# Expert results added to the token rows by accumulating scatters, with each row's share carried beside it

### Which function is being tuned?

```python
logits = flat_x @ Wr
top_vals, top_idx = jax.lax.top_k(logits, TOP_K)                  # TOP_K = 2 of 8
rw = jax.nn.softmax(top_vals.astype(jnp.float32), axis=-1).astype(x.dtype)
combine = jnp.sum(rw[..., None] * jax.nn.one_hot(top_idx, NUM_EXPERTS, dtype=x.dtype), axis=1)
g = jnp.einsum('nc,ech->neh', flat_x, Wg)                         # Wg, Wu: 8 x 128 x 512
u = jnp.einsum('nc,ech->neh', flat_x, Wu)
h = jax.nn.silu(g) * u
eo = jnp.einsum('neh,ehc->nec', h, Wd) * DEPTH_SCALE              # Wd: 8 x 512 x 128
out = jnp.einsum('ne,nec->nc', combine, eo)
...
x = _layernorm(x + _L0_ffn_ref(x, L0_ffn_Wr, L0_ffn_Wg, L0_ffn_Wu, L0_ffn_Wd), axis=-1)
x = _layernorm(x + _L1_attn_ref(x, L1_attn_W_hg, L1_attn_b_hg, L1_attn_W_out, L1_attn_b_out, L1_attn_h0), axis=-1)
```

### What was edited?

The rows that are dispatched get another column: besides the number of the token they carry the share of this pick, which ScalarE makes by a sigmoid of the difference of the two scores (`shares`). The array of results has one row for each token and begins as a copy of x, stored by SyncE in the feed-forward stage (`begin_sums`). VectorE scales each result by its share where it copies it out of PSUM, and the scatters add to the rows. Both picks of a token may be in following blocks, so a block's first scatter waits until both scatters of the block before have landed. The recurrence loads the finished sums.

```diff
+    def shares(self, act, G, q):
+        for j in range(2):
+            act.wait_ge(self.step[j], self.STEPS * G + 12)
+            lead = self.lead[:, bass.ds(2 * G + j, 1), :].rearrange("p g t -> p (g t)")
+            for k in range(2):
+                i = act.activation(self.sent_rows[k][q][j][:, :, D + 1], lead, ACT.Sigmoid, scale=1.0 if k else -1.0)
+            i.then_inc(self.shared, 1)
...
 # feed_forward, SyncE
+                def begin_sums(G):
+                    for j in range(2):
+                        g = 2 * G + j
+                        at = g * GC if isinstance(g, int) else sp.snap(g * GC)
+                        sp.wait_ge(kept, g + 1)
+                        sp.dma_start(mixed.rearrange("(p n) d -> p (n d)", p=P)[:, bass.ds(at, GC)],
+                                     core.X[:, bass.ds(at, GC)]).then_inc(begun, 16)
...
 # plan_blocks
-                act.activation(e2[:, :, :], router.lead[:, :, :], ACT.Exp).then_inc(e_ready, 1)
...
 # gated_experts, GpSimd
                 def give_back(G, u):
                     for t in range(2):
                         pool.wait_ge(y_ready, 2 * (UNROLL * G + u) + t + 1)
+                        if t == 0 and (u or again(G)):
+                            earlier = (G, u - 1) if u else (G - 1, UNROLL - 1)
+                            pool.wait_ge(stored[1 - u % 2], 32 * turn(*earlier, 2))
                         pool.sem_inc(storing, 1)
                         pool.indirect_dma_start(returned,
-                                                bass.IndirectOffsetOnAxis(ap=xs[u][:, t, D:DW].bitcast(U32), axis=0),
+                                                bass.IndirectOffsetOnAxis(ap=xs[u][:, t, D:D + 1].bitcast(U32), axis=0),
                                                 y[u % 2][:, t, :], None, bounds_check=returned.shape[0] - 1,
-                                                oob_is_err=False).then_inc(stored[u % 2], 16)
+                                                oob_is_err=False, compute_op=ALU.add).then_inc(stored[u % 2], 16)
...
 # gated_experts, VectorE
-                        dve.tensor_copy(y[u % 2][:, t, :], out_bank[t]).then_inc(y_ready, 1)
+                        dve.tensor_scalar(y[u % 2][:, t, :], out_bank[t], xs[u][:, t, D + 1:DW], DEPTH_SCALE, ALU.mult, ALU.mult)\
+                           .then_inc(y_ready, 1)
...
 # recurrence, SyncE and VectorE
-        sp.dma_start(self.rows[j][:, :, :], self.by_pick[:, :, bass.ds(at, GC)]).then_inc(self.got[j], 16)
+            sp.wait_ge(applied[j], G)
+        sp.dma_start(self.sum[j][:, :], self.rows_of[:, bass.ds(at, GC)]).then_inc(self.got[j], 16)
...
-                        if again(G):
-                            dve.wait_ge(mixed[j].applied, G)
-                        picks.add(dve, G, j)
-                        dve.wait_ge(picks.used, g + 1)
+                        dve.wait_ge(picks.got[j], 16 * (G + 1))
                         mixed[j].on_vector_first(dve, G, picks.sum[j])
...
-        first_out = nc.dram_tensor("first_out", (2 * B * S, D), F32, kind="Internal").ap()
+        first_out = nc.dram_tensor("first_out", (B * S, D), F32, kind="Internal").ap()
```

More of the change, by code:

```diff
@@ L42 @@
 NBLK = 2 * B * S // BLOCK + E
-DW = D + 1
+DW = D + 2
 DEPTH_SCALE = 12 ** -0.5
@@ L1363, in open @@
         self.sending = sem("sending")
-        self.copied_rows = sem("copied_rows")
+        self.copied_rows, self.shared = sem("copied_rows"), sem("shared")
         self.sent = [[sem(f"sent{q}{j}") for j in range(2)] for q in range(2)]
@@ L1544, in assign @@
                     dve.tensor_copy(self.sent_rows[k][q][j][:, :, D].bitcast(I32),
-                                    self.numbers[:, bass.ds(g, 1), k * TG:(k + 1) * TG].rearrange("p g t -> p (g t)"))
+                                    self.numbers[:, bass.ds(g, 1), 0:TG].rearrange("p g t -> p (g t)"))
             else:
@@ L1552, in send @@
         pool.wait_ge(self.placed, g + 1)
-        if self.carry and 1 in picks:
-            pool.wait_ge(self.copied_rows, g + 1)
+        if self.carry:
+            pool.wait_ge(self.shared, g + 1)
+            if 1 in picks:
+                pool.wait_ge(self.copied_rows, g + 1)
         pool.sem_inc(self.sending, 1)
@@ L1571, in all_sent, with feed_forward @@
                 pool.wait_ge(self.sent[q][j], 16 * 2 * TG * NG // 4)
-def feed_forward(core, name, router, dispatched):
+def feed_forward(core, name, router, dispatched, mixed):
     nc, dram = core.nc, core.dram
@@ L1601, in feed_forward @@
         h_copied, out_done, res_ready = sem("h_copied"), sem("out_done"), sem("res_ready")
+        kept, begun = sem("kept"), sem("begun")
         with nc.Block() as block:
@@ L1609, in _, with load @@
                 router.on_sync(sp)
-                load_groups(sp, core.Y, xs, x_loaded, x_turned)
+                def load(G):
+                    for j in range(2):
+                        at = sp.snap((2 * G + j) * GC)
+                        sp.wait_ge(x_turned, 2 * G + j - 1)
+                        sp.dma_start(xs[j][:, :], core.Y[:, bass.ds(at, GC)]).then_inc(x_loaded[j], 16)
+                def begin_sums(G):
+                    for j in range(2):
+                        g = 2 * G + j
[3 more added lines that the diff above has]
+                                     core.X[:, bass.ds(at, GC)]).then_inc(begun, 16)
+                for j in range(2):
+                    sp.dma_start(xs[j][:, :], core.Y[:, group(j)]).then_inc(x_loaded[j], 16)
+                load(1)
+                with sp.Fori(2, NG // 2) as G:
+                    load(G)
+                    begin_sums(G - 2)
+                begin_sums(NG // 2 - 2)
+                begin_sums(NG // 2 - 1)
+                sp.wait_ge(begun, 16 * NG)
             @block.gpsimd
@@ L1696, in body @@
                 def body(n, q):
-                    last = before(n, q)
+                    last, two_ago = before(n, q), (n - 1, q)
                     G = 2 * last[0] + last[1]
+                    if pair_exists(two_ago[0]):
+                        router.shares(act, 2 * two_ago[0] + q, q)
                     if pair_exists(n):
@@ L1714, in body @@
                             act.activation(core.X[:, group(2 * G + j)].rearrange("p (t d) -> p t d", d=D), first[j][:, :, 0:D],
-                                           ACT.Copy)
+                                           ACT.Copy).then_inc(kept, 1)
                 act.wait_ge(loaded, 64)
                 pair_bodies(act, body)
+                router.shares(act, NG // 2 - 1, 1)
             @block.vector
@@ L1759, in block_plan, with share_plan @@
     return {"block_expert": core.sb(name + "block_expert", [1, NBLK], I32, stack),
-            "block_row": core.sb(name + "block_row", [1, NBLK], I32, stack),
-            "share": core.sb(name + "share", [P, NG, 2, TG], F32, stack)}
+            "block_row": core.sb(name + "block_row", [1, NBLK], I32, stack)}
+def share_plan(core, name, stack):
+    return {"share": core.sb(name + "share", [P, NG, 2, TG], F32, stack)}
 def plan_blocks(core, name, router, plan, dispatched):
@@ L1781, in plan_blocks @@
         expert, row, offset = sb("expert", [1, NBLK]), sb("row", [1, NBLK]), sb("offset", [1, NBLK])
-        e2, total = sb("e2", [P, NG, TG]), sb("total", [P, NG, TG])
-        loaded, step, e_ready = sem("loaded"), sem("step"), sem("e_ready")
+        loaded, step = sem("loaded"), sem("step")
         tail_made, tail_ready, closed = sem("tail_made"), sem("tail_ready"), sem("closed")
@@ L1795, in _ @@
                 sp.wait_ge(closed, 16 * E)
-            @block.scalar
-            def _(act):
-                act.activation(e2[:, :, :], router.lead[:, :, :], ACT.Exp).then_inc(e_ready, 1)
             @block.vector
@@ L1846, in _ @@
                 dve.tensor_scalar(plan["block_expert"][:, :], expert[:, :], 1.0 / R, None, ALU.mult).then_inc(step, 1)
[L1849 to L1856, removed]
 def gated_experts(core, name, plan, dispatched, returned):
@@ L2050, in _, with __init__, load @@
                 results(BODIES - 1, UNROLL - 1)
[L2053 to L2063, removed]
+class Mixed:
+    def __init__(self, core, name, stack, returned):
+        self.rows_of = returned.rearrange("(p n) d -> p (n d)", p=P)
+        self.sum = [core.sb(name + f"sum{j}", [P, GC], stack=stack) for j in range(2)]
         self.got = [core.sem(name + f"got{j}") for j in range(2)]
-    def load(self, sp, G, j):
+    def load(self, sp, G, j, applied):
         g = 2 * G + j
@@ L2070, in load, with load_all @@
         if again(G):
-            sp.wait_ge(self.used, g - 1)
-        sp.dma_start(self.rows[j][:, :, :], self.by_pick[:, :, bass.ds(at, GC)]).then_inc(self.got[j], 16)
-    def load_all(self, sp):
+            sp.wait_ge(applied[j], G)
+        sp.dma_start(self.sum[j][:, :], self.rows_of[:, bass.ds(at, GC)]).then_inc(self.got[j], 16)
+    def load_all(self, sp, applied):
         for j in range(2):
-            self.load(sp, 0, j)
```

(10 more changed lines are left out.)

### What does the profiler show before the change?

How to read it: one execution, slowest core, us unless ns; L and a number is a source line. 1 busy time by engine, 2 the same in 40 slices (tenths; PEclk the granted TensorE clock), 3 DMA queues, 4 the chain that set the end, 5 groups by cost and what they waited for, 6 DMA issues and landing times. The chain is left out here.

```text
span 2403.5 us, 46002 instructions
## 1 busy us (share of the span) xinstructions
PE 1876.5 (78%) x15488; PEld 1406.1 (59%) x15488; DVE 1288.7 (54%) x4297; ACT 1016.7 (42%) x1767; POOL 629.0 (26%) x708
## 2 busy tenths in 40 slices
PE   6999996999997896867716999999466488872930
PEld 3767674677775675555515999999233355541620
DVE  4666665566665796455533333333698434441137
ACT  2555553555554353434411222222577355441213
POOL 0000000000000011266651333333122135555632
PEclk9999998999999897877757999999678788886975
DMA  3111110211110210111115666665210233201235
GB/s 129 41 31 35 37 28 27 58 37 43 44 39 25 69 63 24 50 50 40 44 33 157 192 189 193 190 190 152 77 53 18 78 89 88 79 19 29 67 93 153
DMA packets 157283, 183.42 MB, mean 76 GB/s; under 512 B 59898, under 2 KB 90214, under 8 KB 156923
## 3 DMA queue, kind: packets, MB, share of 16 engines
q1 hardware_dynamic: 140028, 157.79, 22.2%
q0 software_dynamic: 14848, 20.13, 2.6%
q10 hardware_dynamic: 2304, 4.20, 0.5%
HBM read 112.62 MB, written 37.90 MB: 63 GB/s over the span
## 5 line engine op out<-in xcount | busy, mean ns | idle before, releaser
L1936 POOL DMA_INDIRECT first_out<-gated_y,gated_xs x144 | 140.1, 973 | 281.9 <-DVE gated_y L2040 257.7
L2029 DVE TENSOR_TENSOR gated_hT<-psum,gated_gate 128x512 f32<-128x512 f32 x144 | 99.6, 692 | 210.4 <-PE psum L1972 210.4
L1560 POOL DMA_INDIRECT first_in<-first_rows,first_index x128 | 129.3, 1011 | 104.0 <-DVE first_index L1548 64.3
L1560 POOL DMA_INDIRECT second_in<-second_ticket,second_index x128 | 125.2, 978 | 104.3 <-DVE second_index L1548 64.1
L1972 PE MATMUL psum<-gated_xT,gated_wg 128*128 128x256 f32 x576 | 149.0, 381 | 1.5 <-DMA gated_wu<-in_e_wu 1.5
L1972 PE MATMUL psum<-gated_xT,gated_wu 128*128 128x256 f32 x576 | 148.7, 381 | 0.0
L1984 PEld LDWEIGHTS psum<-gated_wd,gated_hT 128*128 128x128 f32 x1152 | 139.9, 192 | 4.9 <-DVE gated_hT L2029 1.3
L1984 PE MATMUL psum<-gated_wd,gated_hT 128*128 128x128 f32 x1152 | 140.3, 275 | 0.9 <-DVE gated_hT L2029 0.9
L2014 ACT ACTIVATE gated_gate<-psum 128x512 f32<-128x512 f32 x144 | 86.0, 597 | 123.8 <-PE psum L1972 123.8
L1972 PEld LDWEIGHTS psum<-gated_xT,gated_wu 128*128 128x128 f32 x576 | 110.0, 191 | 15.1
L255 POOL TENSOR_TENSOR rotary_norm_rstd<-rotary_norm_var,half 128x4 f32<-128x4 f32 x16 | 16.2, 1011 | 386.4 <-DVE rotary_norm_var L210 386.4
(11 more groups left out here) (415 smaller groups left out, 4651.7 us busy)
## 6 DMA issues: line engine op xcount, KB each, us to landing
gated_wg<-in_e_wg SPq DMA_DIRECT2D x72, 256.0 KB, 3.0
gated_wu<-in_e_wu SPq DMA_DIRECT2D x72, 256.0 KB, 3.5
gated_wd<-in_e_wd SPq DMA_DIRECT2D x72, 256.0 KB, 3.0
gated_xs<-first_in SPq DMA_DIRECT2D x72, 129.0 KB, 2.4
recurrence_picks_rows<-first_out SPq DMA_DIRECT2D x16, 512.0 KB, 3.8
returned<-context_zeros SPq DMA_DIRECT2D x16, 512.0 KB, 5.5
last_rows<-returned SPq DMA_DIRECT2D x16, 512.0 KB, 4.2
strided_cT<-in_ctx_last SPq DMA_DIRECT2D x16, 320.0 KB, 3.3
```

What stands on the lines that cost most here:

```text
L1560: pool.indirect_dma_start(array, bass.IndirectOffsetOnAxis(ap=self.index[q][j][:, k, t:t + 1].bitcast(U32), axis=0), what, None, **bounds) ...
L1936: pool.indirect_dma_start(returned, bass.IndirectOffsetOnAxis(ap=xs[u][:, t, D:DW].bitcast(U32), axis=0), y[u % 2][:, t, :], None, bounds_ ...
L2029: dve.tensor_tensor(hT[u % 2][:, 2 * m:2 * m + 2, :].rearrange("p k q -> p (k q)"), up_bank(m), gate[m][:, :], ALU.mult).then_inc(h_ready, 1)
```

### How fast was the old version?

| | before |
|---|---|
| median of 3 runs | 2405.33 us (2404.32 to 2409.39) |
| profiled execution | 2405.36 us, span 2403.5 us |
| busy, share of the span | TensorE 78%, VectorE 54%, ScalarE 42%, GpSimd 26% |
| expert stage, first to last copy of a result | 1294.8 to 1682.5 us |
| recurrence, sums of picks | 1696.3 to 1839.9 us, 64 + 64 multiply-adds of 0.346 us |
| scatters of results | 144 of 0.97 us on GpSimd |

### What was predicted before the run?

It took TensorE (5.46 us a block) to bound the expert stage and VectorE (19.24 of 20.51 us a step) the recurrence, then ScalarE. 2405 - 27 (recurrence) + 14 (scatter loop) = 2392 us, range 2372 to 2450.

### Faster or slower?

Run time went up by 4.5%.

The changed kernel takes 2513.9 us (median of 4 runs, 2508.54 to 2518.63) against 2406.6 us before (median of 4): 1.0448 times as long, 95% interval 1.0432 to 1.0464, or 107 us more. The forecast was 2392 us, within 2372 to 2450.

A forecast was written before the change was run, and what follows sets the result against it.

The forecast's parts named there:

- the gain in the recurrence: Recurrence: a step falls from 20.51 to 17.4 us, 22 us over seven steps, plus about 5 us at the start, together 27 us.
- The loop as the place of the loss: Expert stage: first scatter waits for the last block's second; 1.28 + 2.9 + 0.87 = 5.05 us, under TensorE's 5.46.
- The price of accumulating: Expert stage: reading the target adds 0.6 us, landing in 3.5 us; loop 5.65 us, 14 us lost in 72 blocks.
- The issue on GpSimd: Expert stage: from a block's first scatter to the second's issue, taken as 1.28 us.
- the stated worst case: Expert stage: target read costs half a load more, 1.2 us; loop 6.25 us, 57 us lost, 2435 us; slower given 0.41.
- the sums' 5.5 us: Recurrence: sixteen multiply-adds per step, with their copies of factors, leave at 0.346 us each, 5.5 us a step.
- The prediction's 5 us for the start: Recurrence: the first step starts about 5 us earlier, as its sums were made before anything else could run.
- the 22 us that the prediction had counted: Recurrence: 3.1 us saved in each of seven steps, a step taken as 17.4 us with ScalarE's 16.70 the limit.
- The side work: ScalarE's sigmoids, the stores of x and the scaling of results: claimed to lie in idle time.

### Why was the prediction wrong?

The main cause of the 107 us is one loop. Each block's first scatter waits until the last block's second one has landed, and with accumulating scatters one round of this takes 7.06 us in the mean, where TensorE needs 5.46 us for a block. Over 71 rounds that is some 114 us, nearly all of the 115.5 us by which the expert stage grew. With plain scatters behind the same waits the whole kernel took 2400.4 us; with accumulating ones into two arrays in turn, so that no block waited for the last one, 2402.0 us. The accumulation alone costs nothing here, nor does the wait alone; the two together cost it all. Of the 122 us between the forecast and the measured time some 100 are this loop (71 rounds of 7.06 us and not 5.65), and 20 are the gain in the recurrence, which was 7 us and not 27.

- **The loop as the place of the loss: right.** The prediction named the wait, its parts (second issue, landing, release to issue) and TensorE's 5.46 us as the mark to stay under. With plain scatters its 5.05 us stayed under it, as the run with them showed.
- **The price of accumulating: mis-sized, and this turned the sign.** The prediction let the scatter land 0.6 us later, by the cost of doubling a plain load, and put the loop at 5.65 us. The median landing went from 2.9 to 4.5 us, 1.6 us later. The 0.6 us fits only the end of the stage: in its last 17 us no weights are left to load, the DMA engines are busy for 0.06 of the time (0.61 from 1300 to 1780 us), and an accumulating scatter lands after 2.7 us, where a plain one took 2.1 at the same place in the kernel before. There a round, from one block's first scatter to the next, takes 5.37 us, which would have fitted under TensorE's block:

```profile
1790.01 1.54 POOL L1966 DMA_INDIRECT first_out<-gated_y,gated_xs  x1 [2.01 <-DVE gated_y L2070]
...
1795.38 1.54 POOL L1966 DMA_INDIRECT first_out<-gated_y,gated_xs  x1 [1.98 <-issue]
```

So the late landing goes with the loads of weights beside it. That they cause it is not shown, as no run took them away alone.

- **The issue on GpSimd: left out.** The prediction kept the first part of the loop at 1.28 us. An accumulating scatter holds GpSimd for 1.54 us and not 0.97, so the second one of a block goes out 0.57 us later. Summed by the rows the loop is 1.85 + 4.5 + 0.82 = 7.2 us; the mean over the stage is (1795.38 - 1294.3) / 71 = 7.06 us, by the starts of the first and the last block's first scatter. Even the stated worst case, 6.25 us and 2435 us, had too small a landing and none of the issue.
- **The gain in the recurrence: wrong step.** The prediction took VectorE, busy for 19.24 of 20.51 us, as the limit of a step, and subtracted the sums' 5.5 us down to ScalarE's work. Its window of 20.51 us was 0.85 us short of a step, and the step was a loop of 21.36 us already: ScalarE's gates, behind them on ScalarE the norm of two steps back, then VectorE's residual, which reuses the buffer that this norm reads, then VectorE's norm, products and scan, then the next gates. VectorE's sums were made while it would have waited for that norm. Without them it stands idle instead. These are ScalarE's norm and VectorE's two residuals, first in the kernel before, then in the changed one:

```profile
1755.56 3.22 ACT L240 ACTIVATE X<-recurrence_res,recurrence_norm_offset,recurrence_norm_rstd 128x128 f32 x8
1758.17 0.69 DVE L2280 TENSOR_TENSOR recurrence_res<-psum,X 128x512 f32<-128x512 f32 x1 [0.16 <-issue]
1759.03 0.69 DVE L2280 TENSOR_TENSOR recurrence_res<-psum,X 128x512 f32<-128x512 f32 x1 [0.16 <-issue]
...
1861.30 3.23 ACT L240 ACTIVATE X<-recurrence_res,recurrence_norm_offset,recurrence_norm_rstd 128x128 f32 x8
1863.25 0.69 DVE L2286 TENSOR_TENSOR recurrence_res<-psum,X 128x512 f32<-128x512 f32 x1 [4.95 <-ACT X L240]
1864.77 0.69 DVE L2286 TENSOR_TENSOR recurrence_res<-psum,X 128x512 f32<-128x512 f32 x1 [0.82 <-ACT X L240]
```

The second residual starts 3.47 us behind the start of the norm in both, so the norm held it in the kernel before too, though VectorE had been idle for only 0.16 us.

- **What the recurrence did give:** 6.7 us (7.4 with plain scatters, 7.1 with two arrays), half of it at its start, where the first statistics come 4.7 us behind the stage's first load and not 8.1. The prediction's 5 us for the start were of this kind. With ScalarE's norm put ahead of the gates the whole fell by 22.7 us to 2491.2 us, and a step to 17.1 us: the 22 us that the prediction had counted are there, but they need another order on ScalarE as well as the work taken from VectorE, whose 19.96 us a step with the sums would have left 1.4 us at most.
- **The side work: right.** The sigmoids, the stores of x and the scaled copies (0.35 us for 0.29) lie in idle time: the first load of experts' rows comes at 1279.9 us in the changed kernel and at 1281.6 to 1283.3 in the kernels with plain scatters, with two arrays and with the norm ahead of the gates, against 1282.1 before.

The Trainium skill, "DMA: Bandwidth & Descriptors", section "Rules for kernel authors", says that an accumulating DMA reads its target and writes it later, with nothing to hold the bytes in between, so that one has to wait for the earlier DMA's semaphore. That is why the wait is in the kernel; no run here tried to do without it on the same array.

### What carries over to other kernels?

A wait that ties each round of a pipeline to the landing of the round before makes a loop, and it is to be added up from end to end with the durations of the DMA that will be in it: issue, landing and release; 0.4 us of slack is none where the kind of DMA changes. The duration is to be taken from a stretch with the same traffic beside it: the scatter that landed after 2.7 us at the stage's quiet end took 4.5 within the stage. To accumulate in turn into two arrays takes the wait out of the loop: at the same 1.54 us per scatter the stage then ran at TensorE's pace. That run read only the first array, so what it costs to add the two was not measured. And a busy engine is not yet the limit: VectorE was busy for 19.96 of 21.36 us, yet 4.9 us of its work could go without effect; before work is taken from an engine, look for the buffer or the order that its next instruction will wait for.

### What did the runs show of the hardware that was not expected?

- An indirect scatter of 128 rows of 512 bytes that adds to its target takes 1.54 us on GpSimd, and a plain one 0.97 us. With addition one is 144 packets, without it 32: 132 of them, in the window 1300 to 1660 us, were 19008 packets with two arrays and 4224 in the kernel before, 7.99 MB in both.
- It lands 4.5 us behind its issue (2.8 for the plain one at the same place, behind the same waits). 0.57 us of the 1.7 us lie in the longer issue, if landing is counted from its start. At the stage's quiet end it lands after 2.7 us and the plain one after 2.1, and there the longer issue is nearly the whole difference.
- Without the loop these scatters kept the DMA engines busy for 0.81 of the time, against 0.64 with plain ones, and TensorE was busy without a gap in both.
